# Audio tower: joining the last two hidden slices of a split-precision product, and scaling the first attention's queries and keys before their product

### What does this kernel compute?

```python
q, k, v = jnp.split(qkv, 3, axis=1)             # each (128, 125, 512)
scale = 1.0 / np.sqrt(np.sqrt(ch))              # ch = 125
weight = jnp.einsum('bct,bcs->bts', q * scale, k * scale)
weight = jax.nn.softmax(weight, axis=-1)        # 512 x 512 per sequence
h = jnp.einsum('bts,bcs->bct', weight, v)
...
out = jax.nn.silu(xf @ sw1) * (xf @ sw3) @ sw2  # sw2: 448 x 512, the shared expert
```

### What does the change do?

The hidden values are cut into three slices of 128 and one of 64. In the slice of 64, the stationary operand's lower half holds the low part of the same 64 values, and the weights are laid down twice, so that one matmul gives high x high and low x high together; 11 matmuls take the place of 12. Some of these matmuls stand at another place in TensorE's list. ScalarE multiplies queries and keys by 125^(-1/4) in place before it copies their high part, the small scaling of the maxima goes, and an exponential waits for its own block's maximum alone. ScalarE copies the second attention's input (`xT`) before the high part of the values, and GpSimd takes the values' low part after the indirect stores.

```diff
-        w2s = resident("w2s", [HW, HC, D])
+        w2s = resident("w2s", [P, HC, D])
+        TAIL = HID - 3 * P
...
-                    load(raw_2[:, :, :], sw2.rearrange("(k p) h -> p k h", p=HW))
+                    load(raw_2[:, 0:3, :], sw2[0:3 * P, :].rearrange("(k p) h -> p k h", p=P))
+                    for q in range(2):
+                        load(raw_2[q * TAIL:(q + 1) * TAIL, 3, :], sw2[3 * P:HID, :])
...
-        QS = 1.0 / float(C) ** 0.5
+        QS = 1.0 / float(C) ** 0.25
...
-                        return nc.tensor.matmul(ps[0:C, 6, :], hT[c][0:HW, k, 0:C], w2s[part][0:HW, k, 0:D],
+                        return nc.tensor.matmul(ps[0:C, 6, :], hT[c][:, k, 0:C], w2s[part][:, k, 0:D],
                                                 start=(k == 0 and part == 0 and c == 0), stop=last)
+                    def turn_inner():
+                        for k in range(3):
+                            nc.tensor.transpose(ps[:, 4, k * C:(k + 1) * C], gb[0:C, k * P:(k + 1) * P],
+                                                ident[0:C, 0:C])
+                        return nc.tensor.transpose(ps[0:TAIL, 4, 3 * C:4 * C], gb[0:C, 3 * P:HID], ident[0:C, 0:C])
...
                     if has(3):
-                        down_part(3, 0)
                         down_part(0, 1)
+                        down_part(1, 1)
... (values' transposes)
+                    if has(3):
+                        down_part(2, 1)
+                        pe.wait_ge(hT_lo.sem, hT_lo.at(g))
+                        down_part(0, 0, c=1)
                     if has(0):
                         scores(2)
-                    if has(3):
-                        for k in range(1, HC):
-                            down_part(k, 1)
                     if has(0):
                         scores(3)
... (product with woT, transposes of xn)
-                        pe.wait_ge(hT_lo.sem, hT_lo.at(g))
-                        for k in range(HC):
-                            last = down_part(k, 0, c=1, last=(k == HC - 1))
-                        last.then_inc(dn_ps.sem, 1)
+                        for k in (1, 2):
+                            down_part(k, 0, c=1)
+                        down_part(3, 0)
+                        down_part(3, 1, last=True).then_inc(dn_ps.sem, 1)
... (ScalarE)
+                    nc.scalar.activation(X[b[1] % 2][0:C, 0:2, :], X[b[1] % 2][0:C, 0:2, :], ACT.Copy,
+                                         scale=QS).then_inc(x_scaled.sem, 1)
+                    act.wait_ge(x_scaled.sem, x_scaled.at(b))
                     nc.scalar.activation(qk_high[b[1] % 2][0:C, :, :], X[b[1] % 2][0:C, 0:2, :],
                                          ACT.Copy).then_inc(qk_hi.sem, 1)
...
-                        act.wait_ge(shift_sb.sem, shift_sb.at(t, i // 2 + 1))
+                        act.wait_ge(max_sb.sem, max_sb.at(t, i + 1))
...
-                        nc.scalar.activation(e[:, i, :], ps[:, (i + 1) % 2, :], ACT.Exp, scale=QS,
-                                             bias=shift[:, i:i + 1],
+                        nc.scalar.activation(e[:, i, :], ps[:, (i + 1) % 2, :], ACT.Exp,
+                                             bias=negmax[:, i:i + 1],
...
-                        hi_part(hT, 4, HW).then_inc(hT_hi.sem, 1)
+                        nc.scalar.activation(hT[0][:, 0:3, 0:C], ps[:, 4, 0:3 * C].rearrange("p (k c) -> p k c", k=3),
+                                             ACT.Copy)
+                        nc.scalar.activation(hT[0][0:TAIL, 3, 0:C], ps[0:TAIL, 4, 3 * C:4 * C],
+                                             ACT.Copy).then_inc(hT_hi.sem, 1)
... (VectorE)
-                        dve.wait_ge(max_sb.sem, max_sb.at(t, 2 * k + 2))
-                        nc.vector.tensor_scalar(shift[:, 2 * k:2 * k + 2], negmax[:, 2 * k:2 * k + 2], QS, None,
-                                                ALU.mult).then_inc(shift_sb.sem, 1)
...
-                        lo_part(hT, 4, HW).then_inc(hT_lo.sem, 1)
+                        nc.vector.tensor_tensor(hT[1][:, 0:3, 0:C],
+                                                ps[:, 4, 0:3 * C].rearrange("p (k c) -> p k c", k=3),
+                                                hT[0][:, 0:3, 0:C].bitcast(F32), ALU.subtract)
+                        nc.vector.tensor_tensor(hT[0][TAIL:P, 3, 0:C], ps[0:TAIL, 4, 3 * C:4 * C],
+                                                hT[0][0:TAIL, 3, 0:C].bitcast(F32),
+                                                ALU.subtract).then_inc(hT_lo.sem, 1)
```

More of the change, by code:

```diff
@@ L126, in audio_tower @@
         w3s = resident("w3s", [P, KC, HID])
-        w2s = resident("w2s", [HW, HC, D])
+        w2s = resident("w2s", [P, HC, D])
+        TAIL = HID - 3 * P
+        assert 2 * TAIL == P and HC == 4
         cos_t = sbuf("cos_t", [P, HD], F32, tower)
@@ L154, in audio_tower @@
             raw_3 = sbuf("raw_3", [P, KC, HID], F32, c0)
-            raw_2 = sbuf("raw_2", [HW, HC, D], F32, c0)
+            raw_2 = sbuf("raw_2", [P, HC, D], F32, c0)
             trif = sbuf("trif", [P, P], F32, c0)
@@ L158, in audio_tower @@
             n_loads = [0]
-            N_LOADS = NH + 11
+            N_LOADS = NH + 13
             jobs = [(raw_q[:, j, :], wqkv, P * j) for j in range(KC)]
@@ L226, in _ @@
                         dve.wait_ge(s_hi, len(jobs) + n + 1)
-                        nc.vector.tensor_tensor(w[1][:], raw[:], w[0][:].bitcast(F32), ALU.subtract).then_inc(s_lo, 1)
+                        if n < 2:
+                            nc.vector.tensor_tensor(w[1][:], raw[:], w[0][:].bitcast(F32), ALU.subtract).then_inc(s_lo, 1)
+                    nc.vector.memset(w2s[1][TAIL:P, 3, :].bitcast(F32), 0.0)
+                    nc.vector.tensor_tensor(w2s[1][:, 0:3, :], raw_2[:, 0:3, :], w2s[0][:, 0:3, :].bitcast(F32),
+                                            ALU.subtract)
+                    nc.vector.tensor_tensor(w2s[1][0:TAIL, 3, :], raw_2[0:TAIL, 3, :],
+                                            w2s[0][0:TAIL, 3, :].bitcast(F32), ALU.subtract).then_inc(s_lo, 1)
                 @block.tensor
@@ L262, in audio_tower @@
         negmax = one("negmax", [P, KC])
-        shift = one("shift", [P, KC])
         total = one("total", [P, KC])
@@ L319, in audio_tower @@
         h2_sb, st2_sb, ag2_sb, y_sb = signal("h2_sb"), signal("st2_sb"), signal("ag2_sb"), signal("y_sb")
-        xT_lo, max_sb, shift_sb, yT_lo = signal("xT_lo"), signal("max_sb", KC), signal("shift_sb", 2), signal("yT_lo")
+        xT_lo, max_sb, yT_lo = signal("xT_lo"), signal("max_sb", KC), signal("yT_lo")
         rope_sb, nl_sb, ga_sb, gb_sb = signal("rope_sb", 3), signal("nl_sb"), signal("ga_sb"), signal("gb_sb")
@@ L325, in audio_tower @@
         h3_sb, aT_lo, place = signal("h3_sb"), signal("aT_lo"), signal("place", 5)
-        qk_lo, rope_add, vT_lo = signal("qk_lo"), signal("rope_add"), signal("vT_lo")
+        qk_lo, rope_add, vT_lo, x_scaled = signal("qk_lo"), signal("rope_add"), signal("vT_lo"), signal("x_scaled")
         ve1_sb, rs1_sb, ve2_sb, rs2_sb = signal("ve1_sb"), signal("rs1_sb"), signal("ve2_sb"), signal("rs2_sb")
@@ L554, in step @@
                         pe.wait_ge(rope_sb.sem, rope_sb.at(a))
-                        turn(4, HW, gb).then_inc(hT_ps.sem, 1)
+                        turn_inner().then_inc(hT_ps.sem, 1)
                     if has(1):
@@ L640, in step @@
                         weights(3)
-                        act.wait_ge(vT_sb.sem, vT_sb.at(t))
-                        act.wait_ge(o_ps.sem, o_ps.at(a))
-                        nc.scalar.activation(vT[0][:, :, :], vT_full[:, :, :], ACT.Copy).then_inc(vT_hi.sem, 1)
                     if has(1):
@@ L647, in step @@
                         hi_part(xT, 3, P).then_inc(xT_hi.sem, 1)
+                    if has(0):
+                        act.wait_ge(vT_sb.sem, vT_sb.at(t))
+                        act.wait_ge(o_ps.sem, o_ps.at(a))
+                        nc.scalar.activation(vT[0][:, :, :], vT_full[:, :, :], ACT.Copy).then_inc(vT_hi.sem, 1)
                     if has(2):
@@ L925, in step @@
                         rstd(a, ag1, ve1, rs1, ag1_sb, ve1_sb, rs1_sb, xn_sb)
[L926 to L933, removed]
                     if has(2):
@@ L944, in step @@
                                 oob_is_err=False).then_inc(scattered.of(g), 16)
+                    if has(0):
+                        pool.wait_ge(vT_hi.sem, vT_hi.at(t))
+                        pool.wait_ge(o_ps.sem, o_ps.at(a))
+                        alone(pool)
+                        nc.gpsimd.tensor_tensor(out=vT[1][:, :, 0:C], in0=vT_full[:, :, :],
+                                                in1=vT[0][:, :, 0:C].bitcast(F32),
+                                                op=ALU.subtract).then_inc(vT_lo.sem, 1)
                     if has(1):
```

### What did one profiled run look like?

How to read it: one execution, slowest core, us unless ns; L and a number is a source line. 1 busy time by engine, 2 the same in 40 slices (tenths; PEclk the granted TensorE clock), 3 DMA queues, 4 the chain that set the end, 5 groups by cost and what they waited for, 6 DMA issues and landing times. The chain is left out here.

```text
span 6054.8 us, 103195 instructions
## 1 busy us (share of the span) xinstructions
PE 5857.1 (97%) x30728; PEld 4825.5 (80%) x30728; DVE 4222.9 (70%) x9884; ACT 2834.4 (47%) x5254; POOL 2044.6 (34%) x1725
## 2 busy tenths in 40 slices
PE   5999999999999999999999999799999999999999
PEld 4888888888888888888888887588888888888887
DVE  4777777777777777777777776566666666666665
ACT  3444444444444444444444443344444444444443
POOL 1333333333333333333333332233333333333332
PEclk8999999999999999999999999899999999999999
DMA  2111111111111111111111111566666666666641
GB/s 71 44 46 47 42 43 47 45 42 44 47 45 42 45 48 43 42 45 48 42 43 47 45 42 31 142 161 162 156 156 156 154 157 157 156 156 160 162 120 50
DMA packets 317085, 504.76 MB, mean 83 GB/s; under 512 B 78645, under 2 KB 151349, under 8 KB 316917
## 3 DMA queue, kind: packets, MB, share of 16 engines
q1 hardware_dynamic: 246132, 372.56, 20.3%
q0 software_dynamic: 70912, 131.71, 11.0%
HBM read 379.30 MB, written 140.28 MB: 86 GB/s over the span
## 5 line engine op out<-in xcount | busy, mean ns | idle before, releaser
L1402 POOL DMA_INDIRECT out_dram<-res,goal x280 | 529.2, 1890 | 1120.1 <-DMA out_dram<-res,goal 688.4
L619 ACT ACTIVATE e<-ps,shift 128x512 f32<-128x512 f32 x512 | 347.4, 683 | 672.4 <-DVE shift L718 635.3
L1146 PE MATMUL ps<-rT_hi,up_hi 128*128 128x512 f32 x1960 | 536.7, 395 | 1.6 <-DVE rT_lo L1310 1.6
L1146 PE MATMUL ps<-rT_lo,up_hi 128*128 128x512 f32 x1960 | 536.9, 395 | 0.0
L1146 PE MATMUL ps<-rT_hi,up_lo 128*128 128x512 f32 x1960 | 536.5, 395 | 0.0
L1146 PEld LDWEIGHTS ps<-rT_hi,up_hi 128*128 128x128 f32 x1960 | 369.1, 188 | 90.0 <-issue 2.0
L1146 PEld LDWEIGHTS ps<-rT_lo,up_hi 128*128 128x128 f32 x1960 | 369.1, 188 | 88.1
L1146 PEld LDWEIGHTS ps<-rT_hi,up_lo 128*128 128x128 f32 x1960 | 368.8, 188 | 88.0
L904 POOL TENSOR_SCALAR ve<-ag 125x1 f32<-125x1 f32 x256 | 57.2, 223 | 1125.2 <-DVE ag L734 1086.2
L1238 ACT ACTIVATE uT_hi<-egb 128x512 fp32r<-128x512 f32 (+1 forms) x280 | 177.1, 632 | 540.7 <-DVE egb L1329 540.5
L1233 ACT ACTIVATE eth<-ps 128x512 f32<-128x512 f32 (+1 forms) x280 | 165.5, 591 | 514.7 <-PE ps L1146 514.4
(11 more groups left out here) (210 smaller groups left out, 15235.1 us busy)
## 6 DMA issues: line engine op xcount, KB each, us to landing
raw<-in_L_ffn_w SPq DMA_DIRECT2D x140, 768.0 KB, 5.2
X<-in_x SPq DMA_DIRECT2D x128, 750.0 KB
raw<-in_L_ffn_w SPq DMA_DIRECT2D x70, 896.0 KB, 4.8
normed_rows<-y SPq DMA_DIRECT2D x128, 250.0 KB
out_dram<-h SPq DMA_DIRECT2D x128, 250.0 KB
raw<-in_L_ffn_w SPq DMA_DIRECT2D x210, 128.0 KB, 6.3
rows<-normed_rows,entries POOLq DMA_INDIRECT x280, 3.9
out_dram<-res,goal POOLq DMA_INDIRECT x280
```

The lines of the kernel that those rows point to most:

```text
L619: nc.scalar.activation(e[:, i, :], ps[:, (i + 1) % 2, :], ACT.Exp, scale=QS, bias=shift[:, i:i + 1], accum_out=total[:, i:i + 1]).then_inc ...
L1146: ins = nc.tensor.matmul(ps[:, bank, :], w[a][:, k, col:col + P], rT[b][:, k, :], start=(k == 0 and i == 0), stop=(k == KC - 1 and i == 2))
L1402: nc.gpsimd.indirect_dma_start(out, bass.IndirectOffsetOnAxis(ap=goal[group[1] % 2][:, i:i + 1], axis=0), res[i][:], None, bounds_check=la ...
```

### How fast was the old version?

| what | value |
|---|---|
| time, median of 3 runs | 6056.9 us (6055.64 to 6059.46) |
| profiled execution's own time | 6056.73 us |
| its span | 6054.8 us |
| TensorE busy, whole span | 5857.1 us, 97% |
| VectorE / ScalarE / GpSimd busy | 70% / 47% / 34% |
| stretch 500 to 3300 us (inside the tower): TensorE busy | 2753.17 of 2800 us |
| the same stretch: VectorE, ScalarE, GpSimd busy | 2147.42, 1347.56, 932.54 us |
| the same stretch: granted TensorE clock | 1.00 |
| row maximum of one 128 x 512 block (line 715) | 687 ns |

### What was predicted before the run?

TensorE was taken to set the tower's pace, busy 2753 of 2800 us. A gain of 0.94 us less a 0.2 us charge made -0.74 us a step, -95 us over 128 steps: 5962 us, range 5922 to 6006 us.

### Did it help?

Run time went down by 1.8%.

The changed kernel took 5945.2 us (median of 4 runs, 5944.4 to 5952.1) against 6056.3 us (4 runs, 6055.1 to 6059.5): ratio 0.9818, 95% interval 0.9801 to 0.9835. That is 111 us, 0.87 us for each of the 128 tower steps on average. The router's small multiplication comes once a step. The first of them starts at 137.8 us before and at 131.8 us after, the last at 3779.1 us before and at 3668.6 us after. So 110.5 us are gained by the last of them, and the span is 110.9 us shorter: practically all of the gain lies in the tower. Of this, 6.0 us lie ahead of the first multiplication and 104.5 us in the 127 intervals behind it, 28.67 us long before and 27.85 us after (0.82 us less). What the 6.0 us consist of is not shown.

A forecast was written before the change was run, and what follows sets the result against it.

The forecast's parts named there:

- The main step: Before block 2 of the first attention's scores: block 0's exponential comes about 0.9 us forward, so TensorE's 0.71 us wait vanishes.
- The step that the moved matmuls help to cover the wait: Two down-product matmuls move ahead of block 2; with the earlier exponential they more than cover the 0.71 us.
- The matmul saved: On TensorE, one matmul of twelve goes; weight loads stand 0.23 us apart, so 0.23 us a step is gained.
- the new order of copies on ScalarE and GpSimd: Reordering of ScalarE and GpSimd in the tower: should help by a tenth at most.
- The charge of 0.2 us for ScalarE's second pass over queries and keys: The added 1.07 us pass makes the second attention's transposed-queries copy about 0.4 us late; TensorE charged 0.2 us a step.
- The high and low parts of the hidden values as two instructions each: On ScalarE and VectorE, which have idle time there: costs nothing, or under 0.1 us.
- The sum: Per tower step -0.94 + 0.2 = -0.74 us; over 128 steps -95 us, giving 5962 us.
- The routed experts' block: The routed experts' block stays as it is.

### Why was the prediction right, and where its terms were off?

The forecast was 5962 us (5922 to 6006), the measured time 5945.2 us: the direction and the range held, and the gain was 111 us where 95 us was forecast.

- The main step, that the 0.71 us wait of TensorE before block 2 of the first attention's scores would vanish because the exponential of block 0 no longer waits for the second maximum and the small scaling: right, and it is the main cause of the gain. In the stretch of the tower where the wait summed to 69.0 us (97 steps), none is listed after. With the scaling of queries and keys alone, in the old slices and the old order of matmuls, that wait is gone and the kernel takes 5967.2 us, 90 of the 111 us. The exponential came 0.74 us forward against the start of block 0, not the 0.9 us forecast, which was still enough.
- The step that the moved matmuls help to cover the wait: true only in the absence of the scaling. With the joined and moved matmuls alone 0.45 us of the wait stays and the kernel takes 5977.0 us. That is 80 us by itself. The two halves alone sum to 170 us; the whole change gives 111 us, since both draw on the same wait.
- The matmul saved, put at 0.23 us: about right where it falls. The product with woT starts 4.69 us after block 0 with the scaling alone and 4.44 us after it in the changed kernel, 0.25 us less. Together with the vanished wait the gain up to that product is 0.99 us a step in the timeline, against 0.71 + 0.23 = 0.94 us forecast. Over the whole kernel the joined slices add 22 us to the scaling alone, 0.17 us a step, because of the loss in the next two points. What the new order of copies on ScalarE and GpSimd adds or takes, forecast as a tenth at most, no run takes apart.
- The charge of 0.2 us for ScalarE's second pass over queries and keys, laid on the second attention's scores, was the mis-sized term, and in the wrong place. Those scores wait 0.19 us now and waited 0.17 us before: the late copy fell into slack. With the pass left out the kernel took 5930.1 us, so in the changed kernel it costs 15 us, 0.12 us a step where 0.2 us was charged, and by another way: it moves GpSimd's subtraction of the queries' and keys' low part about a microsecond later, where it holds up a small VectorE multiplication of the router (1.02 us instead of 0.23), and TensorE waits 0.28 us before the router's rank matmul for what comes behind on VectorE, which costs it 0.10 to 0.14 us in the timeline.
- The high and low parts of the hidden values as two instructions each, put at nothing or under 0.1 us: harmless by itself, but the other condition of that loss. The low part takes VectorE 0.84 us in two instructions instead of 0.67 in one. With the scaling alone, where it is one instruction, the router's multiplication took 1.03 us as well, and the rank matmul waited only 0.08 us. With two instructions but without ScalarE's second pass the multiplication took 0.23 us, and no wait stood there. Only both together cost time.
- The sum: in the timeline 1.01 us is gained by the middle of the step and 0.10 to 0.14 us given back at its end, and two successive steps are 0.85 us shorter each (27.81 and 28.00 us instead of 28.66 and 28.85). Over the 127 intervals between the router's multiplications the mean is 0.82 us, 104.5 us in all. Another 6.0 us is gained ahead of the first of them, which the forecast did not name and no run takes apart. So the forecast's 0.74 us a step was 0.08 us short in the steps themselves; the rest of the difference is this start.
- The routed experts' block stayed as it was, as forecast: the tower's last router multiplication starts 110.5 us earlier and the span is 110.9 us shorter.

That a GpSimd instruction running beside it holds up a VectorE one was shown twice. When GpSimd's subtraction was made to wait until the router's small instructions were done, the multiplication was back at 0.23 us, but a later VectorE instruction with two SBUF inputs took 1.66 us instead of 0.17 and ended with GpSimd's, and the kernel took 5991.6 us.

### What carries over to other kernels?

When two results go through one engine in order and share a step (two maxima, then one scaling for both, then the first exponential), the first result pays for the second. Take the shared step off, even at the price of a longer pass elsewhere, if what follows that pass has idle time in front of it. Two remedies for one wait do not add: cost the second one as if the first had worked. And when a change moves a GpSimd instruction, look at which small VectorE instructions fall under it, not only at who needs its result, and at how much slack the instructions behind them have: the same delay of 0.8 us cost nothing in one kernel and 0.12 us a step in the other.

### What did the hardware show that was not expected?

VectorE instructions on 125 x 8 values waited for the end of a GpSimd instruction running beside them: a multiplication by a per-partition scalar, all in SBUF, took 1.02 us instead of 0.23 (128 of them, median 1023 ns), and a multiplication of two SBUF tensors took 1.66 us instead of 0.17; both ended within 0.03 us of GpSimd's. A 128 x 500 subtraction with one input in PSUM and a reciprocal were not held up in the same stretch.

The Trainium skill, page "SBUF — State Buffer", section "Who interferes with whom", describes an exclusive lock on a pair of SBUF ports that the two engines share. When VectorE is in a mode that uses both of its port pairs, which `tensor_scalar` can enter, whichever of the two engines issues first keeps the shared pair for its whole instruction, and the other blocks. A VectorE instruction with two SBUF inputs contends with a GpSimd instruction that reads SBUF. One with at most one SBUF input, outside those modes, does not contend. The times agree: 1.02 us and 1.66 us for the first two kinds, each ending with GpSimd's instruction, and 0.68 us, unchanged, for the subtraction that reads PSUM. That the multiplication was in such a mode is not shown by the trace; its time fits it.
